# Four small pieces of work moved within the step of a three-layer interaction network

## The edit

Four calls change their place in the step; no instruction is added or removed. On ScalarE, in even steps, `x0_hi` comes at slot 10 and so ahead of the first `square_pairs` of slot 12, where it stood behind it. On VectorE the two halves of `merge` for layer index 0 come behind the second and the fourth `fma` of slot 20, where they stood behind the first and the third of slot 22; `stacked_lo` comes behind the first `fma` of slot 22, where it stood behind the first of slot 23. The `scale` calls at slot 23 stay.

```diff
@@ ScalarE, step
                     if n == 6 and parity == 1 and active(v + 3):
                         x0_unit(v + 3)
+                    if n == 10 and parity == 0 and active(v + 4):
+                        x0_hi(v + 4)
                     if n == 10 and parity == 1 and active(v + 5):
                         spread(v + 5)
...
                     if n in PAIRS_AT and active(t0):
                         square_pairs(t0, PAIRS_AT.index(n))
-                    if n == PAIRS_AT[0] and parity == 0 and active(v + 4):
-                        x0_hi(v + 4)
                     if n == 22 and active(t2):
                         relu(1, t2)
@@ VectorE, step
-                        if n == 22 and k in (0, 2) and active(t2):
+                        if n == 20 and k % 2 == 1 and active(t2):
                             merge(0, t2, k // 2)
-                        if n == 23 and k == 0 and active(t1 + 1):
+                        if n == 22 and k == 0 and active(t1 + 1):
                             stacked_lo(t1 + 1)
```

## The program it belongs to

```python
def _cin_layer(xi, x0, W, b):
    Fi, F0 = (xi.shape[1], x0.shape[1])
    Wr = W.reshape(Fi, F0, -1)
    out = jnp.einsum('nie,nje,ijo->noe', xi, x0, Wr) + b[None, :, None]
    return jax.nn.relu(out)
...
e = jnp.stack([tbl_0[ids[:, 0]], ...], axis=1)          # 512 x 48 x 32
x0 = inputs
xs = [x0]
for W, b in ((W1, b1), (W2, b2), (W3, b3)):             # 128 channels each
    xs.append(_cin_layer(xs[-1], x0, W, b))
z = jnp.concatenate(xs, axis=1).sum(axis=-1)
h = jnp.concatenate([z, dense_ctx], axis=1)
h = jnp.maximum(h @ W_top1 + b_top1, 0.0)
h = jnp.maximum(h @ W_top2 + b_top2, 0.0)
y = h @ W_top3
```

## Where the time went without the edit

| | before |
|---|---|
| median of 3 runs | 2390.02 us (2389.4 to 2390.42) |
| the profiled execution: time, span | 2390.02 us, 2388.1 us |
| TensorE (PE) busy | 2307.3 us, 97% |
| VectorE (DVE) busy | 2214.5 us, 93% |
| ScalarE (ACT) busy | 2133.4 us, 89% |
| GpSimd (POOL) busy | 1971.2 us, 83% |
| mean granted TensorE clock, share of full speed | 0.984 |
| chain that ended last | PE 88%, of which the layer matmuls (L521) 76% |

### One profiled run, no edit

How to read it: one execution, slowest core, us unless ns; L and a number is a source line. 1 busy time by engine, 2 the same in 40 slices (tenths; PEclk the granted TensorE clock), 3 DMA queues, 4 the chain that set the end, 5 groups by cost and what they waited for, 6 DMA issues and landing times.

```text
span 2388.1 us, 67815 instructions
## 1 busy us (share of the span) xinstructions
PE 2307.3 (97%) x14174; PEld 1191.7 (50%) x14174; DVE 2214.5 (93%) x8839; ACT 2133.4 (89%) x7973; POOL 1971.2 (83%) x2254
## 2 busy tenths in 40 slices
PE   1699999999999999999999999999999999999999
PEld 0355555555555555555555555555555555555553
DVE  6499999999999999999999999999999999999995
ACT  4589999999999999999999999999999999999995
POOL 7589888888888888888888888888777777777774
PEclk6799999999999999999999999999999999999999
DMA  5133333333333333333333333333333333333331
GB/s 174 29 73 68 70 72 73 66 69 73 71 65 71 72 72 64 72 73 69 67 72 72 71 66 72 72 69 66 72 70 65 68 70 70 63 71 72 68 68 36
DMA packets 150185, 168.19 MB, mean 70 GB/s; under 512 B 111940, under 2 KB 115655, under 8 KB 150120
## 3 DMA queue, kind: packets, MB, share of 16 engines
q0 software_dynamic: 42864, 136.87, 31.1%
q1 hardware_dynamic: 107256, 30.73, 5.7%
HBM read 12.82 MB, written 0.00 MB: 5 GB/s over the span
## 4 chain that ended last, share of the span: by engine, by line
PE 88%; issue 4%; ACT 3%; POOL 2%; DMA 1%; SPq 1%; DVE 1%; ACTq 0%; DVEq 0%; POOLq 0%
PE y L521 76%; PE m L511 8%; PE m L493 3%; ACT work L635 2%; DMA work<-work 1%; POOL zl L396 1%; DVE acc L858 1%; POOL part L361 0%; ACT work L665 0%; ACT zh L663 0%; PE y L546 0%; PE y L599 0%; SPq L257 0%; POOL part L363 0%; POOL emb L301 0%
## 5 line engine op out<-in xcount | busy, mean ns | idle before, releaser
L521 PE MATMUL y<-whi,xT 128*128 128x512 f16 x6144 | 1990.0, 379 | 5.1 <-DMA xT<-lo 3.9
L635 ACT ACTIVATE work<-y,xc 128x128 f32<-128x128 f32 x5632 | 1615.4, 430 | 132.1 <-PE y L521 95.7
L858 DVE SCALAR_TENSOR_TENSOR acc<-y,xc,acc 128x128 f32<-128x128 f32 x5632 | 1616.4, 341 | 72.0 <-PE y L521 65.3
L521 PE MATMUL y<-wlo,xT 128*128 128x512 f16 x3072 | 1164.8, 379 | 0.0
L521 PEld LDWEIGHTS y<-whi,xT 128*128 128x128 f16 x6144 | 599.2, 98 | 624.1 <-ACT work L635 12.5
L521 PEld LDWEIGHTS y<-wlo,xT 128*128 128x128 f16 x3072 | 300.8, 98 | 237.0
L361 POOL TENSOR_TENSOR part<-work 128x512 f32<-128x512 f32 x255 | 324.2, 1271 | 83.3 <-DMA work<-work 61.4
L396 POOL TENSOR_TENSOR zl<-work,zh 128x1152 f16<-128x1152 f32 x128 | 343.3, 2682 | 7.2 <-ACT work L665 7.2
L334 POOL DMA_DIRECT2D work<-work x255 | 229.1, 899 | 103.3 <-ACT work L635 102.4
L301 POOL DMA_INDIRECT emb<-tbl,ids_sb x192 | 201.4, 1049 | 47.0 <-issue 44.2
L665 ACT ACTIVATE work<-m 128x512 f32<-128x512 f32 (+1 forms) x384 | 224.2, 584 | 0.0
(11 more groups left out here) (109 smaller groups left out, 2082.1 us busy)
## 6 DMA issues: line engine op xcount, KB each, us to landing
work<-work POOLq DMA_DIRECT2D x255, 512.0 KB, 4.8
xT<-hi SPq DMA_TRANSPOSE x256, 4.5
xT<-lo SPq DMA_TRANSPOSE x256, 3.4
emb<-tbl,ids_sb POOLq DMA_INDIRECT x192, 2.5
xx<-w SPq DMA_DIRECT2D x4, 768.0 KB
work<-w SPq DMA_DIRECT2D x4, 768.0 KB
x0T<-x0hl SPq DMA_TRANSPOSE x128
wt_sb<-W_top SPq DMA_DIRECT2D x1, 768.0 KB
```

What stands on the lines that cost most here:

```text
L521: ins = nc.tensor.matmul(dst[:], xT[layer][:, parity, a, :], w[layer][:, cols], start=i == 0, stop=i == 2)
L635: nc.scalar.activation(prods[layer][:, a, k * P:(k + 1) * P], bank[:, k * P:(k + 1) * P], ACT.Copy, scale=xc[layer][:, parity, j:j + 1]).t ...
L858: ins = nc.vector.scalar_tensor_tensor(dst, y, col, mine, ALU.mult, ALU.add)
```

## Forecast, written ahead of the run

The prediction took TensorE, busy 399.94 of 400 us, to bound the kernel. It added 44 stalls of 0.47 us, 21 us, with nothing won and the other moves at zero, and predicted 2411 us, range 2389 to 2424.

## Measured

Run time went up by 1.0%.

| | before | after |
|---|---|---|
| median | 2390.02 us (2388.26 to 2390.42, 5 runs) | 2415.6 us (2413.24 to 2416.91, 5 runs) |
| the profiled execution: time, span | 2390.02 us, 2388.1 us | 2412.23 us, 2410.4 us |
| TensorE busy by the page | 2307.3 us, 97% | 2314.6 us, 96% |
| chain that ended last: PE / POOL / ACT / DMA | 88% / 2% / 3% / 1% | 47% / 16% / 15% / 7% |

The change made the kernel slower: ratio 1.0105, with an interval of 1.0092 to 1.0119, or 25.6 us by the medians. The profiled execution is 22.3 us longer in its span than the one of before.

The account below looks back on a forecast made before the run.

Parts of the forecast that it names:

- That nothing could be won: Steady stretch: only order moves, so no gain; ScalarE's 28.1 us of waiting for the merge mostly goes, but no matmul waits.
- The size of a stall: Bank 0, slot 20 to next slot 0: VectorE waits 0.5 us, merges in 0.2; slot 0 starts 0.4 to 0.5 late.
- How often: Each even step while table gathers are issued, to about step 88: 44 times 0.47 is 21 us.
- the step that missed: In the count of stalls: the loss repeats in each even step; no loss was counted for odd steps.
- The rest of the term: ScalarE and GpSimd work for the next sum follows the matmuls, so it moves along and the loss repeats.
- strongest counter-case: First stall gives GpSimd its lead for good, no repeat; with a shorter tail 2388 us, no change (within 0.2%: 0.27).
- Where it stops: After the gathers, about step 88: sum done at 1910.00 against a merge place near 1909.90; almost nothing lost.
- The other two moves: Earlier x0 conversion waits up to 0.3 us for GpSimd, inside ScalarE's slack; stacked remainder moves by four reads: zero.

## Looking back

### Why the prediction was right, and what it missed

The prediction was 2411 us with a range of 2389 to 2424, and 0.68 for slower; the kernel took 2415.6 us.

**The main cause.** The first half of the layer-0 merge was put between the second and third of VectorE's four reads of PSUM bank 0. It needs a sum that GpSimd finishes only about then, so VectorE stands still with half of the bank unread, and the first matmul of the next step, which overwrites that bank, starts late. Moving only the merge gave nearly the whole loss, ratio 1.0096 (2414.57 against 2391.75 us); moving everything else gave 1.0007. In the trace this first matmul is late 50 times by 0.49 us on average. With smaller delays counted too, slot 0, the one that writes this bank, loses 24.8 us between 119.5 and 1719.5 us, and in the kernel before nothing.

**That nothing could be won.** The argument was that TensorE is busy 399.94 of 400 us and that ScalarE's 28.1 us of waiting for the merge hold up no matmul. It held from both sides. The kernel with all but the merge moved let that wait grow to 63.9 us and stayed within 0.17% of the time. With the table gathers left out, so that the sum is early, the kernel before still had 25.5 us of it and took 2386.11 us; with both halves of the merge put right behind the bank's four reads the wait was gone and the time was 2387.27.

**The size of a stall.** The prediction took it from one step: the sum at 1218.74, the merge's turn at 1218.2, the next step's weight load at 1219.10. It had VectorE wait 0.5 us and merge for 0.2, set against 0.3 us of slack between the last read and that weight load, which made the matmul 0.4 to 0.5 us late. In step 60 of the changed kernel the matmul was 0.43 us late, and the median of all 50 stalls is 0.44. Two parts of it were off by 0.1 us each and cancelled, which is luck. VectorE's four reads of the bank took 1.13 us before and 1.95 with the merge between them (1196.61 to 1198.56), so they ended 0.8 us later, not 0.7. And the room was 0.4 us, not 0.3: in the kernel before, the matmul that writes the bank starts at 1219.32, 0.53 us behind the end of the reads, and in the stalled step it started 0.13 us behind them. The weight load is no good mark for that: in step 62 of the changed kernel, where the sum was in time, it came 0.24 us late and its matmul 0.03.

The Trainium skill, "PSUM — Partial Sum Buffer", section "Engine vs sequencer instructions", calls the queues of ScalarE, VectorE and GpSimd strict FIFO. The trace agrees: the last two reads of a bank whose first two had been made by 1197.22 began at 1197.96, only after the merge before them in the program had got its operand at 1197.72.

**How often.** The prediction said once in each even step up to step 88, 44 times 0.47 us, 21 us in all, because it saw the sum late in even steps. The stalls are 50: 40 behind even steps, 20.4 us, and 10 behind odd steps, 3.9 us. So for the even steps the term was right in its sum, and the step that missed is that odd steps lose nothing: the merge waited at 910.24, at 946.00 and then at 964.51 us, 2 steps and 1 step apart. Five even steps have no stall of their own, each right behind an odd step with one. Four of the even ones, steps 2 to 8, in which GpSimd issues two gathers each, lost 4.1 us; why some odd steps are late stays open. That the net loss, 21.3 us by the starts of all matmuls, comes so near to the 21 is in part luck too, since slots other than slot 0 lost 3.5 us less than before, which the prediction did not have.

The rest of the term held: the stalls repeat instead of giving GpSimd a lead for good. In each 200 us from 130 to 1730 the merge waits 5 to 8 times, and the chain that ended last went from 88% TensorE to 47%, with GpSimd 16%, ScalarE 15% and DMA 7%. That is the loop that was argued: bank, matmuls, ScalarE's products, the DMA and GpSimd's sum, merge, bank. The prediction's strongest counter-case, a single stall that isn't repeated, needed the opposite.

**Where it stops.** The loss was to end with the table gathers, at about step 88. The last gather is issued at 1704.3 us, and the last of the 50 stalls is the one behind step 88, at 1701.2 us. Between 1730 and 2300 us TensorE is idle for 0.28 us and no wait for VectorE shows; by the starts of matmuls slot 0 still loses some 0.9 us there, at most 0.27 at a time. The direct test agrees: with the gathers of blocks 1 to 3 left out, the changed kernel took 2391.0 us against 2391.75 us of the kernel before with them, and GpSimd was busy 309.40 instead of 343.45 of 400 us. The kernel before, with the same gathers left out, took 0.9984 of its time with them, and the changed kernel without them 0.9998 of that of the kernel before, so some 0.14% of loss may remain, though the intervals overlap. The trace of the changed kernel without gathers shows it at slot 0, 3.7 us in all: 2.8 us in seven steps in which the merge still waited for a late sum, and 0.9 us, never more than 0.16 at a time, in steps without such a wait, where the merge's own 0.2 us in front of the bank's last reads is left as the likely cause.

**What the prediction did not see.** It named bank 0 alone. With both halves of the merge behind the last read of bank 0, the loss at slot 0 vanished, and still the kernel took 2399.4 us against 2391.75: VectorE's reads in slots 22 and 23 came late, and slots 2 and 3 of the next step, which write those banks, lost 8.0 us instead of 1.9. Without gathers this order too fell back to 0.9994. So of the 1.05% about a third is there even with the merge, and the wait in it, between bank 0's last read and slot 22, and two thirds come from having it ahead of bank 0's last reads. Of the 6.1 us slot 2 took 4.4 and slot 3 took 1.7. Why slot 1, whose bank ScalarE reads, lost 1.6 us more stays open.

**The other two moves.** The x0 conversion was said to wait up to 0.3 us each time inside ScalarE's slack. It waited up to 0.5 us, 5.9 us in 30 times. It and the stacked remainder, moved without the merge, cost nothing that the ratio of 1.0007 (0.9998 to 1.0017) could show.

### What to carry to other kernels

Where one engine is busy all the time, ask of every moved instruction not whom it serves sooner but what it may now wait for, and what the instructions behind it in the same queue release. Find the buffer that the saturated engine needs next, count its slack from the rows, up to the matmul that writes it (here 0.4 us), and keep every wait on a slower engine behind the last read of that buffer. Then do the same for the buffers that come next: here the wait right behind that last read still cost 0.31%. Waiting time of an engine that isn't the limit can double without moving the end (28.1 to 63.9 us, ratio 1.0007), and to take it away is no gain by itself: in the change 27.2 us of it went, and the move that did it made the kernel 25.6 us slower.

### What the runs showed of the hardware

The busy time of TensorE in the profile barely shows such stalls. With both halves of the merge put behind the last read of bank 0 the starts of matmuls came 8.0 us later in all from 119.5 to 1719.5 us (18.3 against 10.3), and the span grew by 10.9 us, while the idle time ahead of the main matmuls went up by only 1.8 us, from 5.1 to 6.9 (the kernel before, then this one):

```profile
L521 PE MATMUL y<-whi,xT 128*128 128x512 f16 x6144 | 1990.0, 379 | 5.1 <-DMA xT<-lo 3.9
...
L521 PE MATMUL y<-whi,xT 128*128 128x512 f16 x6144 | 1991.1, 380 | 6.9 <-DMA xT<-lo 4.1
```

A matmul of 512 columns is shown with 379 ns and starts every 216 ns, so a start that comes up to 160 ns late leaves no idle time behind; only the distances between starts show it. The Trainium skill, "Perfetto Trace Analysis", opens with the warning that matmul busy time is a bad measure because matmuls are pipelined, and these numbers agree.
